# Routed experts in tiles of 128 places: 21 tiles in place of 14 of 256, all expert weights kept in SBUF and copied for the spare tiles

**Trace summary.** How to read it: one execution, slowest core, us unless ns; L and a number is a source line. 1 busy time by engine, 2 the same in 40 slices (tenths; PEclk the granted TensorE clock), 3 DMA queues, 4 the chain that set the end, 5 groups by cost and what they waited for, 6 DMA issues and landing times.

```text
span 596.3 us, 16647 instructions
## 1 busy us (share of the span) xinstructions
PE 523.4 (88%) x6368; PEld 432.4 (73%) x6368; DVE 392.1 (66%) x768; ACT 314.9 (53%) x488; POOL 293.2 (49%) x219
## 2 busy tenths in 40 slices
PE   3699997799999999999999999999999824999990
PEld 1566673477788788788788788788788623998980
DVE  4867568767787787787787787787786530532331
ACT  2467565265765766666666666665756410333320
POOL 4584426476557457457457457357211072232331
PEclk9899998799999999999999999999999855999996
DMA  9600007498375475475475575574482031455623
GB/s 371 223 3 2 1 3 158 80 193 193 98 168 140 108 163 136 114 159 136 117 156 135 122 155 131 127 155 125 85 213 52 2 102 49 141 183 172 213 85 119
DMA packets 32911, 75.86 MB, mean 127 GB/s; under 512 B 15308, under 2 KB 18892, under 8 KB 32788
## 3 DMA queue, kind: packets, MB, share of 16 engines
q1 hardware_dynamic: 31464, 72.42, 48.5%
q0 software_dynamic: 1408, 2.90, 1.4%
HBM read 33.52 MB, written 8.75 MB: 71 GB/s over the span
## 4 chain that ended last, share of the span: by engine, by line
PE 63%; ACT 4%; issue 4%; SPq 4%; DMA 3%; POOL 3%; DVE 1%; ACTq 0%; POOLq 0%
PE PS L1811 14%; PE PS L1795 13%; PE PS L1771 12%; PE PS L1958 8%; PE PS L244 5%; PE PS L1970 4%; ACT k_full L258 2%; ACT P L1370 2%; POOL slots L1307 2%; PE PS L1824 2%; SPq L1144 1%; SPq L1151 1%; PE PS L1826 1%; PE PS L1825 1%; DMA tokens<-slots 1%
## 5 line engine op out<-in xcount | busy, mean ns | idle before, releaser
L1463 DVE TENSOR_REDUCE chunk_max<-PS 128x1 f32<-128x500 f32 x336 | 212.5, 673 | 59.7 <-PE PS L1771 59.6
L1370 ACT ACTIVATE P<-PS 125x896 f32<-125x896 f32 x192 | 172.6, 917 | 129.6 <-PE PS L1795 127.6
L1771 PE MATMUL PS<-k_hi,q_block_hi 128*128 128x500 f32 x336 | 130.3, 439 | 3.2 <-DVE chunk_max L1463 0.9
L267 POOL TENSOR_TENSOR k_lo<-k_full,k_hi 128x500 fp32r<-128x500 f32 x48 | 60.5, 1263 | 133.0 <-ACT k_full L258 133.0
L1795 PE MATMUL PS<-q_stack,k_stack 97*125 97x224 f32 x768 | 121.1, 281 | 2.1 <-ACT P L1370 1.9
L1795 PEld LDWEIGHTS PS<-q_stack,k_stack 97*125 97x125 f32 x768 | 108.9, 190 | 15.8 <-ACT P L1370 6.2
L1811 PE MATMUL PS<-P,values 125*32 125x112 f32 x3072 | 85.1, 263 | 0.8 <-issue 0.7
L1811 PEld LDWEIGHTS PS<-P,values 125*32 125x32 f32 x3072 | 73.3, 111 | 15.2 <-issue 12.3
L1771 PEld LDWEIGHTS PS<-k_hi,q_block_hi 128*128 128x128 f32 x336 | 62.2, 196 | 22.7 <-DVE chunk_max L1463 9.3
L1330 POOL DMA_INDIRECT parts<-results,tokens x28 | 26.8, 958 | 62.4 <-ACT results L1413 58.1
L244 PE MATMUL PS<-mats,ctxT 128*125 128x128 f32 x384 | 49.9, 273 | 0.0
(11 more groups left out here) (201 smaller groups left out, 681.8 us busy)
## 6 DMA issues: line engine op xcount, KB each, us to landing
k_stack<-k_hi SPq DMA_DIRECT2D x128, 187.5 KB, 4.8
ctxT<-ctx_in SPq DMA_DIRECT2D x16, 750.0 KB, 4.3
k_stack<-k_lo SPq DMA_DIRECT2D x64, 187.5 KB, 4.5
w_gate_up<-wgu_in SPq DMA_DIRECT2D x10, 512.0 KB, 3.9
slots<-slots_in SPq DMA_DIRECT2D x1, 5070.0 KB
w_down<-wd_in SPq DMA_DIRECT2D x10, 256.0 KB, 4.1
more_gate_up<-wgu_in SPq DMA_DIRECT2D x4, 512.0 KB, 3.9
tokens<-slots SPq DMA_DIRECT2D x14, 130.0 KB, 4.0
```

Of the source, the lines that this page charges most:

```text
L267: nc.gpsimd.tensor_tensor(k_lo[:, j, k], k_full[:, k], k_hi[:, j, k].bitcast(F32), ALU.subtract).then_inc(k_lo_ready, 1)
L1370: nc.scalar.activation(P[:, t % RING, :].rearrange("p (a n) -> p a n", a=2), PS[0:KR, 2 * (t % 2):2 * (t % 2) + 2, 0:HALF], ACT.Exp).then_ ...
L1463: nc.vector.tensor_reduce(out=chunk_max[:, n // KC, n % KC:n % KC + 1], in_=PS[:, max_bank(b, n), 0:KW], axis=AX.X, op=ALU.max).then_inc(m ...
L1771: nc.tensor.matmul(PS[:, max_bank(b, n), 0:KW], q_block_hi[:, j, 128 * t:128 * t + 128], k_hi[:, j, KW * c:KW * c + KW], start=True, stop= ...
```

**Old kernel.**

| what | value |
|---|---|
| median of three runs | 597.38 us |
| profiled execution: its time, span in the trace | 598.44 us, 596.3 us |
| TensorE busy, share of the span | 523.4 us, 88% |
| VectorE, ScalarE, GpSimd busy | 392.1, 314.9, 293.2 us |
| last matmuls of the attention scores | start 471.32 us |
| rows scattered to `slots`, last one landed | 475.41 to 498.01 us |
| first gate matmul of the experts | starts 501.56 us |
| last scaling of results by ScalarE starts | 583.0 us |
| the two last scatters by GpSimd start | 583.60, 584.86 us |
| one table entry read into a register of SyncE | 272 ns (median of 6) |
| last store of the table by VectorE | starts 517.7 us |

**Reference program.**

```python
def _moe_forward(x, gate_w, wg, wu, wd):          # E, I, K = 8, 512, 2
    x_flat = x.reshape(-1, h)                     # 896 tokens x 128
    logits = x_flat @ gate_w.T
    top_v, top_i = jax.lax.top_k(logits, K)
    probs = jax.nn.softmax(top_v.astype(jnp.float32), axis=-1).astype(logits.dtype)
    one_hot = jax.nn.one_hot(top_i, E, dtype=probs.dtype)
    combine = jnp.einsum('tk,tke->et', probs, one_hot)
    def body(acc, ws):
        wge, wue, wde, we = ws
        hidden = jax.nn.silu(x_flat @ wge.T) * (x_flat @ wue.T)
        return (acc + we[:, None] * (hidden @ wde.T), None)
    out, _ = jax.lax.scan(body, jnp.zeros_like(x_flat), (wg, wu, wd, combine))
    return out.reshape(b, s, h)
```

**Modification.** Tiles have 128 places, so there are 8 tiles of the experts themselves and 13 spare ones, 21 in all. Each tile takes 8 matmuls of 128 columns for gate and up, 4 for down, one transpose, one silu, one multiply and one scatter. The weights of all 8 experts are loaded once into SBUF (`experts`, 48 KB a partition): two experts after the scores of the last batch but one, six after the last scores. ScalarE and VectorE wait for all of them before their first tile. A spare tile's weights are copied from `experts`, at an address from a register, to a ring of three buffers: gate and up by ScalarE, down by VectorE. The table is worked out before the first tile in place of during the second, and ScalarE and VectorE read its 13 entries into registers before their first tile.

```diff
-TILE = 256
+TILE = 128
...
-            TILES, ROWS_RING = E + EXTRA, 4
+            TILES, ROWS_RING, COPIES = E + EXTRA, 8, 3
...
-            more_gate_up = sb3("more_gate_up", [128, 2 * I])
-            more_down = sb3("more_down", [128, IT, D])
-            tokens = sb3("tokens", [128, ROWS_RING, 2, WIDTH])
+            experts = sb3("experts", [128, E, 3 * I])
+            copied_experts = sb3("copied_experts", [128, COPIES, 3 * I])
+            tokens = sb3("tokens", [128, ROWS_RING, WIDTH])
             tokensT = sb3("tokensT", [128, 2, TILE])
             gated = sb3("gated", [128, 2, IT, TILE])
             hidden = sb3("hidden", [128, 2, IT, TILE])
-            results = sb3("results", [128, 2, 2, D])
+            results = sb3("results", [128, 2, D])
...
+            def expert_of(n):
+                return experts[:, n, :] if n < E else copied_experts[:, n % COPIES, :]
+
+            experts_loaded = [sem(f"experts_loaded_{e}") for e in range(E)]
+            gate_up_copied = sem("gate_up_copied")
+            down_copied = sem("down_copied")
+
+            def load_expert(sp, e):
+                sp.dma_start(experts[:, e, 0:2 * I], wgu_in[e]).then_inc(experts_loaded[e], 16)
+                sp.dma_start(experts[:, e, 2 * I:3 * I].rearrange("p (t n) -> p t n", t=IT), wd_in[e]
+                             ).then_inc(experts_loaded[e], 16)
...
-                        if isinstance(b, int) and b == B - 3:
-                            sp.wait_ge(k_projected, KC * B)
-                            for e in range(2):
-                                load_expert(sp, e, e, GATE_UP[e], DOWN[e])
-
                     pipelined(sp, period, B)
 
-                    sp.wait_ge(x2_ready, PAIRS)
-                    load_expert(sp, 2, 2, GATE_UP[2], DOWN[2])
+                    sp.wait_ge(s_done, KT * (B - 1))
+                    sp.wait_ge(stack_loaded[1], 16 * STACK_DMAS * PAIRS)
+                    for e in range(2):
+                        load_expert(sp, e)
+                    sp.wait_ge(s_done, KT * B)
+                    for e in range(2, E):
+                        load_expert(sp, e)
 
                     def load_tokens(n, first):
                         r = n % ROWS_RING
                         if n >= ROWS_RING:
-                            sp.wait_ge(moved[r], 32 * (n // ROWS_RING))
-                        sp.dma_start(tokens[:, r, :, :], slots[bass.ds(first, TILE), :].rearrange("(a p) c -> p a c", p=128)
-                                     ).then_inc(tokens_loaded[r], 16)
-
-                    def load_weights(n, e):
-                        sp.wait_ge(down_done, 2 * (n - 2))
-                        load_expert(sp, e, n % 3, GATE_UP[n % 3], DOWN[n % 3])
+                            sp.wait_ge(moved[r], 16 * (n // ROWS_RING))
+                        sp.dma_start(tokens[:, r, :], slots[bass.ds(first, TILE), :]).then_inc(tokens_loaded[r], 16)
 
                     sp.wait_ge(placed, 16 * 2 * PAIRS)
-                    for n in range(ROWS_RING - 1):
-                        load_tokens(n, n * REGION)
-                    for n in range(3, E):
-                        load_weights(n, n)
+                    for n in range(E):
                         load_tokens(n, n * REGION)
                     sp.wait_ge(table_ready, 1)
                     for x in range(EXTRA):
-                        e = sp.value_load(table[0:1, 0, x:x + 1], min_val=0, max_val=E - 1)
                         first = sp.value_load(table[0:1, 1, x:x + 1], min_val=0, max_val=BLANK + x * TILE)
-                        load_weights(E + x, e)
                         load_tokens(E + x, first)
...
-                        pool.wait_ge(results_ready, 2 * (n + 1))
-                        for a in range(2):
-                            row = tokens[:, n % ROWS_RING, a, D + 1:D + 2].bitcast(U32)
-                            nc.gpsimd.indirect_dma_start(parts, bass.IndirectOffsetOnAxis(ap=row, axis=0),
-                                                         results[:, n % 2, a, :], None).then_inc(moved[n % ROWS_RING], 16)
+                        pool.wait_ge(results_ready, n + 1)
+                        row = tokens[:, n % ROWS_RING, D + 1:D + 2].bitcast(U32)
+                        nc.gpsimd.indirect_dma_start(parts, bass.IndirectOffsetOnAxis(ap=row, axis=0), results[:, n % 2, :], None
+                                                     ).then_inc(moved[n % ROWS_RING], 16)
...
-                    def silu(n, q):
-                        act.wait_ge(gate_done, 2 * n + q + 1)
+                    def silu(n):
+                        act.wait_ge(gate_done, n + 1)
+                        if n == 1:
+                            act.wait_ge(gated_ready, 1)
                         if n >= 2:
-                            act.wait_ge(hidden_ready, 2 * (n - 2) + q + 1)
-                        nc.scalar.activation(gated[:, n % 2, 2 * q:2 * q + 2, :], PS[:, q, :].rearrange("p (t n) -> p t n", t=2),
+                            act.wait_ge(hidden_ready, n - 1)
+                        nc.scalar.activation(gated[:, n % 2, :, :], PS[:, n % 2, :].rearrange("p (t n) -> p t n", t=IT),
                                              ACT.Silu).then_inc(gated_ready, 1)
 
                     def weigh_results(n):
-                        act.wait_ge(down_done, 2 * n + 2)
+                        act.wait_ge(down_done, n + 1)
                         if n >= 2:
-                            act.wait_ge(moved[(n - 2) % ROWS_RING], 32 * ((n - 2) // ROWS_RING + 1))
-                        for a in range(2):
-                            nc.scalar.activation(results[:, n % 2, a, :], PS[:, 6 + n % 2, D * a:D * a + D], ACT.Copy,
-                                                 scale=tokens[:, n % ROWS_RING, a, D:D + 1]).then_inc(results_ready, 1)
+                            act.wait_ge(moved[(n - 2) % ROWS_RING], 16 * ((n - 2) // ROWS_RING + 1))
+                        nc.scalar.activation(results[:, n % 2, :], PS[:, 6 + n % 2, 0:D], ACT.Copy,
+                                             scale=tokens[:, n % ROWS_RING, D:D + 1]).then_inc(results_ready, 1)
+
+                    def copy_gate_up(n, e):
+                        act.wait_ge(up_done, n - COPIES + 1)
+                        for side in range(2):
+                            part = slice(I * side, I * side + I)
+                            nc.scalar.copy(copied_experts[:, n % COPIES, part].unsqueeze(1), experts[:, bass.ds(e, 1), part]
+                                           ).then_inc(gate_up_copied, 1)
 
                     copy_sums(B - 1)
                     act.wait_ge(y3_ready, 3)
                     nc.scalar.copy(slot_rows[:, 1, PAIRS - 1, 0:D], slot_rows[:, 0, PAIRS - 1, 0:D]).then_inc(rows_doubled, 1)
                     exp_weights(1)
                     nc.scalar.activation(gated[:, 1, 0, 0:1], C["ones"][:, 0:1], ACT.Silu)
+                    act.wait_ge(table_ready, 1)
+                    numbers = [act.value_load(table[0:1, 0, x:x + 1], min_val=0, max_val=E - 1) for x in range(EXTRA)]
+                    for e in range(E):
+                        act.wait_ge(experts_loaded[e], 32)
                     for n in range(TILES):
-                        for q in range(2):
-                            silu(n, q)
+                        silu(n)
                         if n >= 1:
                             weigh_results(n - 1)
+                        if E <= n + 2 < TILES:
+                            copy_gate_up(n + 2, numbers[n + 2 - E])
                     weigh_results(TILES - 1)
...
+                    dve.wait_ge(slots_ready, 2)
+                    plan_extras()
+
                     def copy_tokens(n):
                         dve.wait_ge(tokens_turned, n + 1)
                         if n >= 2:
-                            dve.wait_ge(up_done, 2 * (n - 1))
+                            dve.wait_ge(up_done, n - 1)
                         nc.vector.tensor_copy(tokensT[:, n % 2, :], PS[:, 4 + n % 2, 0:TILE]).then_inc(tokens_copied, 1)
 
-                    def multiply(n, q):
-                        dve.wait_ge(gated_ready, 2 * n + q + 1)
-                        dve.wait_ge(up_done, 2 * n + q + 1)
+                    def multiply(n):
+                        dve.wait_ge(gated_ready, n + 1)
+                        dve.wait_ge(up_done, n + 1)
                         if n >= 2:
-                            dve.wait_ge(down_done, 2 * (n - 1))
-                        nc.vector.tensor_tensor(hidden[:, n % 2, 2 * q:2 * q + 2, :], gated[:, n % 2, 2 * q:2 * q + 2, :],
-                                                PS[:, 2 + q, :].rearrange("p (t n) -> p t n", t=2), ALU.mult
+                            dve.wait_ge(down_done, n - 1)
+                        nc.vector.tensor_tensor(hidden[:, n % 2, :, :], gated[:, n % 2, :, :],
+                                                PS[:, 2 + n % 2, :].rearrange("p (t n) -> p t n", t=IT), ALU.mult
```

(87 more changed lines are left out.)

**After the run.** Run time went down by 2.5%.

The changed kernel takes 585.55 us (median of four runs, 584.70 to 587.34) against 598.25 us for the kernel before in the same comparison: ratio 0.975, 95% interval 0.971 to 0.979, so 12.7 us faster. The profiled execution has a span of 585.2 us, 11.1 us less than before. The forecast was 579.0 us, 573 to 587.

What follows compares the result with a forecast made beforehand. The prediction took TensorE to bound the experts. From 597.4 us it subtracted 19.1 for the tiles and 1.3 for a scatter, and added 2.0 of allowances: 579.0 us, range 573 to 587.

Steps and rivals of the forecast that it cites:

- TensorE's time for half the columns: Expert tiles on TensorE: gate and up 1.73 us, down 0.89, transpose 0.11, so 2.73 us a tile, 57.3 us for 21.
- ScalarE's copies: Spare tiles: two copies of about 0.62 us each; ScalarE's work, some 2.4 us with gaps, fits beside TensorE's 2.73 us.
- The strongest rival: Spare tiles: copies ahead of the next silu stop all overlap, 4.65 us a tile, about 604 us; chance of slower 0.03.
- The multiply "just does" fit within the next gate: Expert tiles: VectorE's multiply of 0.69 us ends within the next gate's 0.87 us; 1.5 us allowed for such waits.
- Thirteen register reads for 0.5 us: Ahead of the first tile: VectorE and ScalarE read the table at 0.27 us a read; 0.5 us allowed.
- Six experts loaded in time: Before the experts: 4.7 MB loaded from 472 us at 175 GB/s, in by 499 us, ahead of the first gate at 501.6.
- One scatter less at the end, 1.3 us: Behind the last tile: one scatter less takes off 1.3 us.
- the allowances of 1.5 and 0.5: Added to the forecast sum: 1.5 us for waits like the multiply's in the tiles, 0.5 us for the register reads.
- 19.1 + 1.3: Forecast savings in the experts' stage: 19.1 us from TensorE's shorter tiles, 1.3 us from one scatter less.

**Why the prediction was right in its direction and 6.6 us too low.**

The main cause of the outcome (12.7 us faster, where 18.4 were forecast): TensorE bound the experts before and binds them after, and the change lets it compute 21 x 128 = 2,688 places in place of 14 x 256 = 3,584. From the first gate matmul to the last scatter of results the stage went from 83.3 to 67.1 us. With seven blank tiles added, so that the number of places was that of before, the kernel took 608.9 us against 600.2 for the kernel before: the gain was gone. The weights kept in SBUF gain nothing by themselves, but let so short a tile run at that pace: with the spare tiles' weights loaded by DMA tile by tile as before, the tokens behind them on the same queue, the kernel took 608.9 us against 602.3 for the kernel before, with 4.9 us a spare tile in place of 3.02. TensorE waited there for the tokens; whether other orders of loading would keep up was not tested. Both of these kernels were run once.

Point by point:

- **TensorE's time for half the columns: right within 0.06 us a tile.** I had halved the times of gate and up and of the transpose: 1.73 and 0.11 us against 1.79 and 0.11 measured. Over 21 tiles the 0.06 us are 1.3 us. The down before, 16 records of 128 columns in 1.78 us, was the nearer row for gate and up of 128 columns. The claim that ScalarE's copies, forecast from a cast of 0.62 us, fit beside it was right: they take 0.61 us each, and ScalarE is busy 6.93 of 10 us. The strongest rival, copies that serialize the tile and 604 us, did not come about.
- **The multiply "just does" fit within the next gate: this step failed, and it was the larger part.** I compared 0.69 us of multiply with 0.87 us of gate and allowed 1.5 us in all. The multiply starts 0.1 us after the up's last record and ends 0.69 us later, which is 0.1 us before the gate ends. But its result is the operand that the down loads as weights. That load takes 0.2 us and can't start before the multiply ends, so it is over only after the gate. In tiles of 256 the second multiply was done 0.57 us ahead of the load (553.30 against 553.87 us in the timeline of before). The down took 1.12 us where I had 0.89: 0.23 x 21 = 4.8 us. With the multiply in two halves, the first of which releases the first weight load, the down took 0.90 us, a tile 2.79 us in place of 3.02, and the stage from the first gate to the last scatter of results 62.9 us in place of 67.1; the kernel took 581.6 us against 600.2 for the kernel before.
- **Thirteen register reads for 0.5 us: this step failed.** I took 0.27 us from the load instruction alone; on VectorE the load is 0.30 us and a whole read 0.61 us, with a register operation, an assertion and gaps. The table was ready at 497.4 us, and the reads ended at 505.6 us, where 13 of 0.27 would have ended at 500.9, ahead of the turned tokens (502.96). With VectorE's reads moved to where each entry is needed, the time from the last scatter to `slots` to the first gate fell from 8.2 to 5.1 us, and the kernel took 582.3 us against 600.2 for the kernel before.
- **Six experts loaded in time: right, with room.** I reckoned with 175 GB/s, a mean over a stretch that asked for no more. The transfers ran at 357 GB/s from 480 to 490 us, and the weights were in by 492 us.
- **One scatter less at the end, 1.3 us: right in kind.** It is part of the 16.2 us by which the stage became shorter. From the last scatter on both kernels take nearly the same, 11.4 and 11.6 us.

The sum corrected: 579.0, less the allowances of 1.5 and 0.5, plus 1.3 and 4.8 for the pace and 3.1 for the reads, is 586.2 us; 585.6 was measured. That it comes so near is in part luck. By the traces the stage of the experts lost 4.2 us against the forecast (16.2 shorter in place of 19.1 + 1.3), and not 6.1: beside its tiles it holds 3.7 us now (67.1 less 21 x 3.02) and held 6.9 before (83.3 less 14 x 5.46), and only 1.3 of that difference was forecast. The start lost 2.2 us and not 3.1, since a single small tile is loaded and turned 0.8 us sooner. The 4.2, the 2.2 and the 0.2 at the end give 583.6 us, and the early part of the kernel alone differs by up to 2.7 us from one execution to the next. The forecast range held the time because it reached 8 us up, not because its allowances, 2.0 us for what cost 6.4 in the traces, were right.

What stays open: the ratios of the edited kernels (0.969 with the reads moved, 0.969 with the multiply in halves, 0.967 with both, against 0.975 for the change) have overlapping intervals, so the 3.1 and 4.2 us rest on the stages in the traces, one trace for each kernel. What delays the early part in some executions is open too.

**What to carry to other kernels.**

A tile that is halved halves the time that hides its latencies, not the latencies. So for each operation that TensorE waits for, compare its end with the moment at which the *weight load* of its result has to start, not with the end of the matmuls ahead of it; if there is less than a load's time between them, signal the first half by itself. Reads of a run-time table are priced as a whole (load, arithmetic on the register, range test), and belong where they are used, behind the first tile. Smaller tiles pay by the places that they leave out, and only if what each tile brings with it, here 0.79 MB of weights and the tokens asked for behind them, is there in the shorter time of a tile.

**What the runs showed of the hardware that I had not expected.**

- One table entry read into a register cost VectorE 0.61 us: 0.30 us for the load, 0.18 for the register operation, 0.02 for the assertion, the rest gaps.
- A multiply of 512 columns took 0.69 us, and two of 256 columns one behind the other 0.75 us from the first start to the last end, so cutting in half cost 0.06 us.
- All seven traces go through the same stages in their first 98 us, and there the granted clock from 30 to 45 us was 0.91 in two of them and 0.77 to 0.80 in the five others; in these the first maximum of the cross attention came 1.9 to 2.7 us later.
- With the weights loaded tile by tile, TensorE was busy 38.7 of 50 us and its granted clock averaged 0.86 in place of 1.00. It went between 1.00 and 0.50, the two levels of 2.4 and 1.2 GHz: busy for 0.62 us from 528 to 532 us, it was granted 0.50 from 532 to 535, while it worked throughout, and 1.00 from 536.
